# A hybrid state-space block on one core: where du's second half and the first half's second norm are turned

### What is the reference?

```python
# x: (4, 1024, 128); d_inner 256, 16 states, 4 taps
x = x + mamba(layernorm(x))
x = x + tanh(layernorm(x) @ weight @ aux1 @ aux2 + bias)
x = x + attention(layernorm(x))
x = x + tanh(layernorm(x) @ weight @ aux1 @ aux2 + bias)

def mamba(x):
    xs, res = split(x @ W_in)
    u = silu(conv4(xs) + conv_b)
    dt, B, C = split(u @ W_x)
    delta = softplus(dt @ W_dt + b_dt)
    h[t] = exp(delta[t] * A) * h[t-1] + delta[t] * B[t] * u[t]    # 256 channels x 16 states
    y = sum_n(h[t] * C[t]) + u * D
    return (y * silu(res)) @ W_out
```

### What does the change do?

The turns of du for the second half of a sequence (duT2, duT3) go from steps 21 and 22 to steps 13 and 14, between the second and the third group of the convolution, and xs2 and xs3 move two steps back. ScalarE copies duT2 and duT3 out at q = 11 (before: 15), and xs3, with the Silus behind it, at q = 15 (before: 14). The turn of the second norm of the first half (hT0) goes from step 59 to step 5 of the next pass, its copy from the end of the pass to q = 7 of the next; for the last sequence both stand behind the last pass, ahead of the FFN. duT has one buffer in place of two.

```diff
@@ -117,7 +117,7 @@

         z_exp = sb("z_exp", [P, DT, L], mamba)
         delta = sb("delta", [P, 2 * DT * L], mamba)
-        duT = sb("duT", [P, 2 * TT * DI], mamba)
+        duT = sb("duT", [P, TT * DI], mamba)
         ffn_t = sb("ffn_t", [P, HALF], mamba)


@@ -225,12 +225,13 @@
                 return ["xnT0", "xnT1", "xs0", "xs1", "xs2", "xs3", "xdbl0", "xdbl1", "bt0", "bt1", "z0", "z1", "z2", "z3",
                         "gate0", "gate1", "gate2", "gate3", "duT0", "duT1"]
             if b == NB:
-                return ["ffn0", "yt2", "yt3", "out1", "hT1", "ffn1"]
+                return ["hT0", "ffn0", "yt2", "yt3", "out1", "hT1", "ffn1"]
             return ((["xnT0", "xnT1"] if prep else []) + (["yt2", "yt3"] if carry else [])
-                    + (["xs0", "xs1", "xs2", "xs3"] if prep else []) + ["duT2", "duT3"] + (["out1", "ffn0"] if carry else [])
+                    + (["hT0"] if carry else []) + (["xs0", "xs1"] if prep else []) + ["duT2", "duT3"] + (["xs2", "xs3"] if prep else [])
+                    + (["out1", "ffn0"] if carry else [])
                     + (["xdbl0", "xdbl1", "bt0", "bt1", "z0", "z1", "z2", "z3"] if prep else [])
                     + ["yt0", "yt1"] + (["hT1"] if carry else []) + ["out0"] + (["ffn1"] if carry else [])
-                    + (["gate0", "gate1", "gate2", "gate3", "duT0", "duT1"] if prep else []) + ["hT0"])
+                    + (["gate0", "gate1", "gate2", "gate3", "duT0", "duT1"] if prep else []))

         ORDER = [(b, job) for b in range(-1, NB + 1) for job in jobs_of(b)]
         PLACE = {key: k for k, key in enumerate(ORDER)}
@@ -281,10 +282,10 @@
         def gate_at(b, half, piece):
             return gate[:, (2 * b + half) % 3, piece * HALF:(piece + 1) * HALF]

-        AT = {"xnT0": 1, "xnT1": 2, "yt2": 3, "yt3": 4, "xs0": (5, 6, 7, 8), "xs1": (9, 10, 11, 12), "xs2": (13, 14, 15, 16),
-              "xs3": (17, 18, 19, 20), "duT2": 21, "duT3": 22, "out1": (23, 24, 25, 26), "ffn0": (25, 27), "xdbl0": (28, 29), "xdbl1": (30, 31),
+        AT = {"xnT0": 1, "xnT1": 2, "yt2": 3, "yt3": 4, "xs0": (5, 6, 7, 8), "xs1": (9, 10, 11, 12), "duT2": 13, "duT3": 14,
+              "xs2": (15, 16, 17, 18), "xs3": (19, 20, 21, 22), "hT0": 5, "out1": (23, 24, 25, 26), "ffn0": (25, 27), "xdbl0": (28, 29), "xdbl1": (30, 31),
               "bt0": 32, "bt1": 34, "z0": 35, "z1": 36, "z2": 38, "z3": 39, "yt0": 41, "yt1": 42, "hT1": 43, "out0": (44, 45, 46, 47),
-              "ffn1": (49, 50), "gate0": 51, "gate1": 52, "gate2": 53, "gate3": 54, "duT0": 55, "duT1": 56, "hT0": 59,
+              "ffn1": (49, 50), "gate0": 51, "gate1": 52, "gate2": 53, "gate3": 54, "duT0": 55, "duT1": 56,
               "skip0": (24, 26), "skip1": (40, 48),

               "yg1": 2, "ln1": (10, 13), "norm1": (19, 21), "x1_1": 29, "ln2_1": 30, "yg0": HU + 1, "xdbl_out": (34, 35), "norm2_1": 37,
@@ -556,7 +557,7 @@
                                      p_a[:, bank, :].rearrange("p (t n) -> p t n", n=P)[:, :, R:R + NS], ACT.Copy).then_inc(s_empty[bank], 1)

             def duT_out(turn, k):
-                first = side(turn if k >= 2 else turn + 1, TT * DI) + 2 * k * DI
+                first = 2 * k * DI
                 take_out(turn, f"duT{k}", duT[:, first:first + 2 * DI], ACT.Copy)

             def yt_out(turn, k):
@@ -603,7 +604,7 @@
                     act.wait_ge(s_tr, turned_by(b, 2 * q - 6) + TR0)
                     for t in range(TPH):
                         col = side(b, TT * NS) + (half * TPH + t) * NS + i
-                        first = side(b, TT * DI) + (half * TPH + t) * DI
+                        first = (half * TPH + t) * DI
                         last = nc.scalar.activation(duB[:, q % NQ, t, :], duT[:, first:first + DI], ACT.Copy, scale=b_tok[:, col:col + 1])
                     last.then_inc(s_duB, 1)

@@ -630,17 +631,19 @@
                         for k in range(2, 4):
                             if due(f"yt{k}"):
                                 yt_out(b, k)
+                        if due("hT0"):
+                            hT_out(b, 0)
                     if prep:
                         for k in range(4):
                             if due(f"xs{k}"):
                                 xs_out(b, k)
+                    for k in range(2, 4):
+                        if due(f"duT{k}"):
+                            duT_out(b, k)
                     if due("xs3"):
                         if prep:
                             silu_u(b)
                         silu_gate(b)
-                    for k in range(2, 4):
-                        if due(f"duT{k}"):
-                            duT_out(b, k)
                     if carry and due("ffn0"):
                         ffn_out_half(b, 0)
                     if prep:
@@ -663,9 +666,6 @@
                         for k in range(2):
                             if due(f"duT{k}"):
                                 duT_out(b, k)
-                    if due("hT0"):
-                        hT_out(b, 0)
-
                 for q in range(NSH):
                     if q == NS:
                         wait_emptied(act, b, "duT2")
@@ -697,6 +697,7 @@
             wait_emptied(act, -1, "duT1")
             for b in range(NB):
                 act_turn(b)
+            hT_out(NB, 0)
             ffn_out_half(NB, 0)
             for k in range(2, 4):
                 yt_out(NB, k)
@@ -830,7 +831,7 @@
             def ln2_norm(b, c):
                 dve.wait_ge(s_rstd[1], half_of(b, c))
                 if b > 0:
-                    wait_full(dve, b - 1 + c, f"hT{c}")
+                    wait_full(dve, b, f"hT{c}")
                 rstd_diagonal(1, c).then_inc(s_xn[1], 1)

             def multiply(b, q, dt):
@@ -1217,12 +1218,12 @@
                     last.then_inc(s_full, 1)

             def do_hT(turn, c):
-                pe.wait_ge(s_xn[1], half_of(turn - c, c))
+                pe.wait_ge(s_xn[1], half_of(turn - 1, c))
                 turn_scaled(turn, f"hT{c}", x_res, 1, c)

             def do_ffn(turn, c, part):
                 if part == 0:
-                    wait_emptied(pe, turn - 1 + c, f"hT{c}")
+                    wait_emptied(pe, turn, f"hT{c}")
                     nc.tensor.matmul(start_job(turn, f"ffn{c}"), ones_row[:, :], f_brow[:, :].unsqueeze(1).to_broadcast([1, TPH, DM]),
                                      start=True, stop=False, skip_group_check=True)
                     return
@@ -1279,13 +1280,15 @@
                         for k in range(2, 4):
                             if v == AT[f"yt{k}"]:
                                 do_yt(b, k)
+                        if v == AT["hT0"]:
+                            do_hT(b, 0)
+                    for k in range(2, 4):
+                        if v == AT[f"duT{k}"]:
+                            do_duT(b, k)
                     if prep:
                         for k in range(4):
                             if v in AT[f"xs{k}"]:
                                 do_xs(b, k, AT[f"xs{k}"].index(v))
-                    for k in range(2, 4):
-                        if v == AT[f"duT{k}"]:
-                            do_duT(b, k)
                     if carry and v in AT["out1"]:
                         do_out(b, 1, AT["out1"].index(v))
                     if carry and v in AT["ffn0"]:
@@ -1316,9 +1319,6 @@
                         for k in range(2):
                             if v == AT[f"duT{k}"]:
                                 do_duT(b, k)
-                    if v == AT["hT0"]:
-                        do_hT(b, 0)
-
             pe.wait_ge(s_cen, 1)
             pe.wait_ge(s_w0, 32)
             nc.tensor.matmul(p_tr[:, 2, :], cen[:, :], w_in, start=True, stop=True).then_inc(s_wcen, 1)
@@ -1351,6 +1351,7 @@
                 do_duT(-1, k)
             for b in range(NB):
                 pe_turn(b)
+            do_hT(NB, 0)
             for part in range(2):
                 do_ffn(NB, 0, part)
             for k in range(2, 4):
```

### What did one profiled run look like?

How to read it: one execution, slowest core, us unless ns; L and a number is a source line. 1 busy time by engine, 2 the same in 40 slices (tenths; PEclk the granted TensorE clock), 3 DMA queues, 4 the chain that set the end, 5 groups by cost and what they waited for, 6 DMA issues and landing times. The chain is left out here.

```text
span 710.2 us, 10738 instructions
## 1 busy us (share of the span) xinstructions
PE 552.3 (78%) x3436; PEld 434.6 (61%) x3436; DVE 562.9 (79%) x840; ACT 482.0 (68%) x925; POOL 495.1 (70%) x483
## 2 busy tenths in 40 slices
PE   5866988977796898789689876578866777988953
PEld 3335656766665777776567665467743566777842
DVE  3066999996998898799499879989932498999950
ACT  2349879997979699797879979879812324543321
POOL 1013898798998779889487989969942746777212
PEclk9877999999999998999899999999985999999875
DMA  5041423213432131344212143424110100100000
GB/s 166 10 142 41 149 93 104 83 60 105 136 108 98 52 100 65 105 129 129 66 63 87 60 130 116 128 69 115 35 31 15 30 15 16 31 16 16 30 16 30
DMA packets 43867, 53.11 MB, mean 75 GB/s; under 512 B 5346, under 2 KB 22948, under 8 KB 43812
## 3 DMA queue, kind: packets, MB, share of 16 engines
q1 hardware_dynamic: 42676, 52.41, 24.2%
q10 hardware_dynamic: 1136, 0.02, 0.1%
HBM read 47.70 MB, written 2.62 MB: 71 GB/s over the span
## 5 line engine op out<-in xcount | busy, mean ns | idle before, releaser
L441 POOL TENSOR_TENSOR hC<-h,c_all 128x512 f32<-128x512 f32 x256 | 340.7, 1351 | 73.2 <-DVE h L901 27.6
L1254 PE MATMUL p_y<-ident,hC 128*128 128x128 f32 x1024 | 162.5, 286 | 22.9 <-POOL hC L441 18.0
L616 ACT ACTIVATE dA<-delta,a_neg 128x512 f32<-128x512 f32 x256 | 168.4, 712 | 9.0 <-DVE h L901 8.8
L901 DVE TENSOR_TENSOR_SCAN h<-dA,p_tr 128x512 f32<-128x512 f32 x128 | 149.5, 1200 | 24.9 <-ACT dA L616 11.7
L607 ACT ACTIVATE duB<-duT,b_tok 128x256 f32<-128x256 f32 x384 | 162.8, 497 | 0.7 <-issue 0.4
L901 DVE TENSOR_TENSOR_SCAN h<-dA,h_last,p_tr 128x512 f32<-128x512 f32 x128 | 156.0, 1258 | 7.2 <-POOL hC L441 3.9
L1254 PEld LDWEIGHTS p_y<-ident,hC 128*128 128x128 f32 x1024 | 125.6, 147 | 50.7 <-POOL hC L441 35.8
L1243 PE MATMUL p_tr<-ident,duB 128*128 128x128 f32 x768 | 124.5, 290 | 37.8 <-ACT duB L607 27.9
L1243 PEld LDWEIGHTS p_tr<-ident,duB 128*128 128x128 f32 x768 | 94.7, 149 | 75.8 <-ACT duB L607 41.2
L1160 PE MATMUL p_a<-xnT,w_conv 128*128 128x512 f32 x128 | 63.5, 596 | 1.4 <-ACT yg L565 1.4
L844 DVE TENSOR_TENSOR p_tr<-z_exp,b_all 128x512 f32<-128x512 f32 x64 | 59.2, 926 | 0.0
(11 more groups left out here) (152 smaller groups left out, 857.7 us busy)
## 6 DMA issues: line engine op xcount, KB each, us to landing
c_all<-bc_scratch SPq DMA_DIRECT2D x128, 256.0 KB, 3.2
b_all<-bc_scratch SPq DMA_DIRECT2D x32, 256.0 KB, 3.6
x_in<-in_L_attn_a_x_dram SPq DMA_DIRECT2D x4, 512.0 KB, 5.0
x_res<-in_L_attn_a_x_dram SPq DMA_DIRECT2D x8, 256.0 KB, 4.2
xa<-xs SPq DMA_DIRECT2D x8, 256.0 KB, 2.7
out_dram<-ob SPq DMA_DIRECT2D x8, 256.0 KB, 2.3
h<-in_L_attn_a_conv_w_dram SPq DMA_DIRECT2D x1, 512.0 KB, 6.8
bc_scratch<-xdbl SPq DMA_DIRECT2D x4, 128.0 KB, 3.0
```

Source lines behind the costliest of these rows:

```text
L441: pool.tensor_tensor(hC[:, k, :], h[:, k, :], c_all[:, q % NC, :], ALU.mult).then_inc(s_hC, 1)
L616: nc.scalar.activation(dA[:, q % NQ, dt, :], delta[:, first:first + HALF], ACT.Exp, scale=a_neg[:, dt * NS + i:dt * NS + i + 1]).then_inc( ...
L901: nc.vector.tensor_tensor_scan(h[:, k, :], dA[:, q % NQ, dt, :], p_tr[:, k, :], h_last[:, v - HU:v - HU + 1] if half else 0.0, ALU.mult, A ...
L1254: last = nc.tensor.matmul(p_yT[:, at:at + P], hC[:, k, t * P:(t + 1) * P], ident[:, :], is_transpose=True, start=(v % HU == 0 and t % 2 == ...
```

### How long did it take before?

| | before |
|---|---|
| median of three runs | 711.91 us (708.93 to 712.52) |
| profiled execution, its own time | 712.14 us |
| its span in the profile | 710.2 us |
| VectorE busy | 562.9 us (79%) |
| TensorE busy | 552.3 us (78%) |
| GpSimd busy | 495.1 us (70%) |
| ScalarE busy | 482.0 us (68%) |
| VectorE busy, 180 to 320 us | 127.66 us of 140 |
| VectorE busy, 320 to 460 us | 124.30 us of 140 |
| TensorE's granted clock, 180 to 320 us | 0.93 of full speed |

### What did the forecast say?

VectorE's scans were taken to set the pace in the four recurrent passes. Gains of 18.1 and 9.4 us less a 1.7 us tail gave 25.8 us gross, about 16 kept: 696 us, range 687 to 706.

### Did it help?

The edit saved 1.4% of the run time.

| | before | after |
|---|---|---|
| median | 710.85 us (4 runs) | 700.92 us (4 runs) |
| lowest and highest | 708.93 to 712.52 | 700.38 to 701.73 |
| ratio after to before | | 0.9862, 95% interval 0.9832 to 0.9893 |
| profiled execution, its own time | 712.14 us | 701.73 us |
| its span | 710.2 us | 699.8 us |

The change made the kernel 9.9 us faster, or 11.0 us against the median of 711.91 us known at the prediction; 15.9 us against that median had been forecast (696 us, 687 to 706). To see where the time went, the traces are cut at scans. The first rows are the start of a scan counted from the first scan of the kernel; the others are read from the same traces.

What follows compares the result with a forecast made beforehand.

Steps and rivals of the forecast that it cites:

- The waits in the middle of a pass: Bank wait before the second half's output projection vanishes: 6.3 us of scan gaps plus 11.8 us at the residual addition.
- The Silus would be paid again at the transposes of state 16: Silus now stand immediately before the spreading of state 16, so TensorE waits there one or two us.
- The pass boundaries: At three boundaries ScalarE's 2.48 us wait for the turned norm, making scans 3.12 us late, should nearly vanish: 9.4 us.
- The tail: After the last pass, the norm's turn (1.06 us) and copy (0.60 us) stand before the FFN: plus 1.7 us.
- The sum: Whole kernel: 18.1 + 9.4 - 1.7 = 25.8 us gross gain, of which about 16 us were kept.
- The discount of 10 us: Cut from 25.8 us gross to about 16 us, for the Silu wait, the later convolution and little slack.
- the first late convolution: The first later convolution waits for du's copy; a reason for keeping about 16 us, given no size.
- little slack: ScalarE and GpSimd have little slack to follow a faster VectorE; a reason for keeping about 16 us, unsized.

### Why the time came out as it did

**The main cause.** Before the change ScalarE copied du's turn out of its PSUM bank only behind four Silus, two table loads and two decays. TensorE, which had to start the output projection in that bank, stood 4.40, 6.58 and 2.71 us there in passes 1, 2 and 3 (counted from 0), with the scans' transposes queued behind it. Moving du's turns eight steps ahead takes that away. Moved alone they gave 699.5 us (ratio 0.984 to the kernel before), with 15.5 us fewer from the first scan to the last; and a kernel that left every turn where it was, and only put ScalarE's Silus behind the copies, gave 700.1 us (ratio 0.985) and the same time from first to last scan to 0.2 us. So it is the place of the copy in ScalarE's queue that counts, not the place of the turns in TensorE's.

Each of the two table loads took 1.28 us, and the switch ahead of the Silus 1.31 us as a whole: the copy ahead of it ended at 337.45 us and the first Silu began at 338.76 us. The Trainium skill gives, in "ScalarE: Activation LUTs", section "What ACT_TABLE_LOAD costs", about 1.28 us for the load and 1.38 us of draining on top. The trace agrees on the load and not on the second part.

**Step by step.**

- *The waits in the middle of a pass, forecast at 18.1 us.* Right in mechanism, a little too large: the stretch of steps 28 to 36, of a pass's 64 scans, became 4.2, 7.4 and 3.4 us shorter in passes 1 to 3, 15.0 us together. In pass 2 the residual addition still waits 1.69 us, and new short waits came up behind those removed: 0.87 and 1.44 us in passes 1 and 2, of VectorE for the finished sum of the first half.
- *The Silus would be paid again at the transposes of state 16, one or two us.* Wrong for the passes that have the output projection: TensorE waited 0.19 us for ScalarE there in pass 2 and nothing in passes 1 and 3. In pass 0 it waited 1.41 us (before: 0.85 us), which cost the scans nothing.
- *The pass boundaries, forecast gross at 3 x 3.12 = 9.4 us.* Mis-sized, by 6.2 us. The first scans' waits went from 3.12, 3.12, 3.15 to 1.03, 2.23, 2.98 us, 3.1 us in all, and the stretches from step 60 to step 4 became 3.2 us shorter. (All three waits were real, though only two of them, 6.3 us, are in the 9.8 us for transposes that the prediction quoted.) ScalarE's 2.48 us wait for the turned norm was real too, but a second wait ended right behind it: TensorE's queue holds the first transposes of the next pass behind the last sums of the old one, and these follow GpSimd's products. With the first two transposes issued one step earlier the first scans waited 1 us, and the third one 1.24 us: the wait moved, and the scans won 1.1 us.
- *The tail, forecast at +1.7 us.* Right for what it counted, the turn and its copy: in a kernel whose chain behind the last scan had the work of the full change, they took 2.32 us with the clock partly low, which is an estimated 1.7 us at 2.4 GHz. What it put at nothing was the clock. From the last scan to the residual addition it took 11.9 us before the change, 14.5 us in that kernel and 18.9 us in the full change, where TensorE was granted 0.50 to 0.53 of full speed, the 1.2 GHz level, in place of 1.00, the 2.4 GHz level. So about 5.2 of the 7.0 us added are the clock. With the last pass's turn back in its old place the chain still took 15.9 us, 4.0 us over the kernel before with the same work, at 1.2 GHz for 10.2 us. A further 1.7 us went between that addition and VectorE's first step of the attention, where the clock was low for 23.9 us (before: 20.5 us); in all seven kernels that stretch took 32.9 to 33.0 us where it was low for 23.9 us, and 31.3 us where it was low for 20.5 us. So 8.7 us were lost where 1.7 us were forecast, the largest error of the sum.
- *The sum.* Forecast 25.8 us gross, about 16 us kept. Measured in the profiles: 20.0 us in the scans (15.0 in the middle, 3.2 at the boundaries, 1.8 elsewhere), less 7.0 and 1.7 us behind them, less 1.6 us ahead of the first scan, plus 0.6 us in the attention: 10.4 us up to rounding, the difference of the two spans. The discount of 10 us was needed, but mostly not for its reasons (a wait behind the Silus, the first late convolution, little slack): it covered two boundaries' worth of gain that did not come and a clock that nobody had counted. That the time fell into the range is in this part luck.

**The norm's half of the change.** Alone it made the kernel 0.5% slower (714.4 us), at the low clock too. On top of du's turns it saved 4.5 us in the scans (439.4 to 434.9) and lost 7.0 us behind them. With the moved turn kept at the three boundaries and the last pass as before, the kernel took 695.7 us, 5.2 us under the full change and 3.8 us under du's turns alone, with 4.4 us fewer in the scans than these. So the move pays at the boundaries and loses at the end.

**What stays open.** Why the clock fell at 500.3 us for 17 us in the full change. With the next pass's first transposes a step earlier it was low for 3.4 us there, and with the turn out of the chain for 10.2 us; with every turn in its old place and only the Silus moved it was low for 3.4 us. So the turn does not decide it. The Trainium skill says in "TensorE: Matmul & The Clock Gate", section "What's actually happening", that the clock is throttled by default and that activity releases it. The traces agree as far as they go: TensorE was busy 6.2 of the 10 us before the clock fell, and 10.0 of the 10 us ahead of these. But before the change it had been busy 8.0 of 10 us when the clock fell at 514.2 us, and with the transposes a step earlier 5.7 of 10 us, and both times the clock was low for 3.4 us only. No run here tells what makes the difference. Open as well is whether the full change would lose as much behind the last scan if the stretch fell elsewhere: no kernel had the moved turn in the last pass and the full clock throughout.

### What carries over to other kernels?

When an in-order engine waits for a buffer, look at what stands ahead of the releasing copy in the other engine's queue: here moving four Silus behind two copies was worth as much as moving the work itself. Before counting a removed wait in full, find the next one that ends just behind it; at these pass boundaries it left a third of the gain. And a job that moves to the next pass has no next pass at the end: treat the last one apart, where it lies on the only chain left.

### What did the runs show of the hardware?

The granted clock can cost as much as an edit gives. Behind the last scan TensorE's chain took 14.5 or 18.9 us with the same work, by where the clock stood at 1.2 GHz. From VectorE's first step of the attention to the end, which no edit touched, the profiled executions took from 149.9 to 153.7 us. In the two slowest TensorE fell to 1.2 GHz 32.7 us behind that step, for 6.8 us; in the kernel before 33.1 us behind it for 3.4 us, and that one took 150.5 us; in the three quickest 29 us behind it for 6.8 us, so the length of the low stretch does not tell its price. As an estimate from this spread of 3.8 us, kernels that differ by less than about 4 us are better compared by their scans than by their medians.

A wait shown as "issue" can be a wait for another engine: the 5.60 us ahead of a scan ended 0.10 us behind the transposes that it needed.
